# One turn of an output stage reordered: transpose inside the product, one broadcast compare, a normalisation moved to ScalarE

## The diff under test

In each turn from the second on, the transposes of tile i-1 go between chunks 12 and 13 of the product of tile i. ScalarE copies the transposed tile out before it waits for the residual of tile i. The eight compares that make `whose` become one compare of two broadcast operands. `ln2` is made by ScalarE as scale times x plus bias; VectorE makes the bias column.

```diff
@@ TensorE
-                t_y.on(product(i, 0, HCN))
-                if i >= 1:
+                if i >= 1:
+                    product(i, 0, 12)
                     turn(i - 1)
+                    t_y.on(product(i, 12, HCN))
+                else:
+                    t_y.on(product(i, 0, HCN))
                 if i >= 3:
                     lists(i - 3)
@@ ScalarE
+            def normed(i):
+                s.wait_ge(v_nm.sem, i + 1)
+                s_ln2.on(s.activation(ln2[:, i, :], x1[i % 3][:, :], AF.Identity, bias=stat["nm"][:, i:i + 1],
+                                      scale=rec2[:, i + 1, 1:2]))
+
             for i in range(NTOK):
+                if i >= 1:
+                    turned(i - 1)
                 s.wait_ge(v_s.sem, i + 1)
                 if i >= 1:
                     s.wait_ge(s_q2.sem, i)
                 s_q1.on(s.activation(junk[:, :], s_sb[i % 2][:, :], AF.Square, accum_out=stat["sq"][:, i:i + 1]))
-                if i >= 1:
-                    turned(i - 1)
                 roots(i)
                 if i >= 1:
                     scores(i - 1)
                 s.wait_ge(v_x1.sem, i + 1)
                 s.wait_ge(s_q1.sem, i + 1)
                 s_q2.on(s.activation(junk[:, :], x1[i % 3][:, :], AF.Square, accum_out=stat["sxq"][:, i:i + 1]))
+                if i >= 1:
+                    normed(i - 1)
             turned(NTOK - 1)
             roots(NTOK)
             scores(NTOK - 1)
+            normed(NTOK - 1)
@@ VectorE
-            def normed(i):
-                v_ln2.on(v.tensor_scalar(ln2[:, i, :], x1[i % 3][:, :], col("m2", i), rec2[:, i + 1, 1:2],
-                                         ALU.subtract, ALU.mult))
+            def bias(i):
+                v_nm.on(v.scalar_tensor_tensor(col("nm", i), col("m2", i), -1.0, rec2[:, i + 1, 1:2], ALU.mult, ALU.mult))
...
-                for k in range(KE):
-                    v_step.on(v.tensor_scalar(whose[i % 2][:, k, :], keyl[:, i, :], k8[:, k:k + 1], None, ALU.is_equal))
+                v_step.on(v.tensor_tensor(whose[i % 2][:, :, :], keyl[:, i, :].unsqueeze(1).broadcast_to([128, KE, NE]),
+                                          k8[:, :].unsqueeze(2).broadcast_to([128, KE, NE]), ALU.is_equal))
...
                 stream(i)
+                if i >= 1:
+                    bias(i - 1)
                 if i >= 3:
                     run(i - 3)
                 if i >= 1:
                     select(i - 1)
-                    normed(i - 1)
             variances(NTOK)
             reciprocals(NTOK)
+            bias(NTOK - 1)
             keys(NTOK - 2)
```

More of the change, by code:

```diff
@@ L172, in build @@
     s_q2 = signal("x1_squared")
-    v_ln2 = signal("ln2_made")
+    v_nm = signal("ln2_bias_made")
+    s_ln2 = signal("ln2_made")
     v_var2 = signal("two_variances_made")
@@ L531, in build @@
     x1T = [sb(sC, f"x1T{i}", [128, DC, 128]) for i in range(2)]
-    stat = {k: sb(sC, "c_" + k, [128, NTOK]) for k in ("sum", "sq", "ta", "sx", "sxq", "tb", "m2")}
+    stat = {k: sb(sC, "c_" + k, [128, NTOK]) for k in ("sum", "sq", "ta", "sx", "sxq", "tb", "m2", "nm")}
     var2 = sb(sC, "var2", [128, NTOK + 1, 2])
@@ L655, in _ @@
                 d_x1[i % 3].on(y.dma_start(x1_d[128 * i:128 * i + 128, :], x1[i % 3][:, :]), 16)
-                y.wait_ge(v_ln2.sem, i + 1)
+                y.wait_ge(s_ln2.sem, i + 1)
                 d_ln2.on(y.dma_start(ln2_d[128 * i:128 * i + 128, :], ln2[:, i, :]), 16)
@@ L815, in stream @@
                     v.wait_ge(s_q2.sem, i - 2)
-                    v.wait_ge(v_ln2.sem, i - 2)
+                    v.wait_ge(s_ln2.sem, i - 2)
                 v_x1.on(v.scalar_tensor_tensor(x1[i % 3][:, :], s_sb[i % 2][:, :], rec2[:, i, 0:1], xc[i % 4][:, :],
@@ L935, in _ @@
             run(NTOK - 1)
-            normed(NTOK - 1)
     sC.close()
```

## The computation

```python
x = x + _layernorm(_L0_attn_ref(_layernorm(x), ...))       # the output stage makes this x ("x1")
x = x + _layernorm(_L0_ffn_ref(_layernorm(x), ...))        # it also makes this inner norm ("ln2")
...
y = outputs * g_out @ W_out                                # end of _L0_attn_ref, K = 2048
return y + residual
...
logits = jnp.einsum('th,eh->te', x, gate_w)                # _gate: 32 experts, 4 groups, 8 chosen
scores = jax.nn.sigmoid(logits)
...
_, topk_idx = jax.lax.top_k(masked, TOP_K)
```

## The kernel as it stood

| | us |
|---|---|
| median of 3 runs | 2167.04 (2164.26 to 2378.01) |
| the profiled execution | 2166.53 |
| its span, slowest core | 2165.0 |
| output stage on that core: first product starts | 505.1 |
| last product's residual starts | 746.3 |
| last selection-dependent step (`widx`) | 783.56 |
| PE busy / DVE busy / ACT busy, whole span | 85% / 45% / 32% |

### Its profile

One profiled execution on the slowest core, in us unless ns is written; L12 is line 12 of the kernel. 1 busy time (PEld: TensorE's weight loads), 2 busy tenths in 40 slices (PEclk: granted clock), 3 DMA queues, 4 the chain that ended last, 5 costly groups with the idle time before them and its releaser, 6 DMA issues. The chain is left out here.

```text
span 2165.0 us, 32711 instructions; the slowest of 8 cores (2139.6 to 2165.0 us)
## 1 busy us (share of the span) xinstructions
PE 1835.0 (85%) x9891; PEld 911.9 (42%) x9891; DVE 964.6 (45%) x2237; ACT 703.3 (32%) x1021; POOL 798.6 (37%) x844
## 2 busy tenths in 40 slices
PE   4899999998888726599899799999997999897752
PEld 2444444443444413255444354454453455443320
DVE  5544444443666641133233233333332333168887
ACT  2422222222444412133233233333332333234432
POOL 0010000000465553255454354455453554346552
PEclk9999999998888757899999999999998999998985
DMA  8799999999997167967979889849768777799997
GB/s 208 99 132 126 123 125 121 124 117 138 155 184 159 55 148 198 257 184 203 268 192 269 245 199 271 243 136 237 218 153 251 182 197 225 210 327 319 324 329 262
DMA packets 137384, 428.26 MB, mean 198 GB/s; under 512 B 49758, under 2 KB 50151, under 8 KB 125696
## 3 DMA queue, kind: packets, MB, share of 16 engines
q0 software_dynamic: 98192, 293.08, 67.6%
q1 hardware_dynamic: 39024, 133.10, 16.9%
HBM read 1048.55 MB, written 155.21 MB: 556 GB/s over the span
## 5 line engine op out<-in xcount | busy, mean ns | idle before, releaser
L462 PE MATMUL pj<-xn_fm,wa 128*128 128x512 bf16 x2048 | 450.3, 383 | 7.2 <-ACT xn_fm L506 7.2
L1056 PE MATMUL pu<-big,xT 128*128 128x512 bf16 x1032 | 260.0, 398 | 86.4 <-DMA big<-pc,widx 86.1
L462 PEld LDWEIGHTS pj<-xn_fm,wa 128*128 128x128 bf16 x2048 | 201.9, 99 | 254.4 <-issue 18.3
L1182 DVE TENSOR_TENSOR hd<-sg,pu 128x512 bf16<-128x512 f32 x159 | 109.5, 689 | 397.2 <-PE pu L1056 289.4
L1069 PE MATMUL pyy<-big,hT 128*128 128x512 bf16 x1032 | 249.8, 386 | 3.8 <-DVE hT L1173 3.8
L1115 ACT ACTIVATE ys<-pyy 128x512 f32<-128x512 f32 x159 | 94.9, 597 | 486.2 <-PE pyy L1069 395.7
L1046 PE MATMUL pg<-big,xT 128*128 128x512 bf16 x1032 | 245.5, 381 | 3.1 <-ACT xT L1109 2.5
L972 POOL DMA_INDIRECT xg<-ln,xidx x159 | 160.0, 1006 | 219.8 <-PE pxt L1036 197.3
L578 POOL DMA_INDIRECT big<-wf,widx x129 | 127.7, 990 | 201.4 <-PE pu L1056 139.8
L1141 DVE COPY ys<-pyy 128x512 f32<-128x512 f32 x159 | 110.0, 692 | 172.2 <-PE pyy L1069 138.3
L1235 POOL DMA_INDIRECT big<-y,slot x128 | 145.3, 1135 | 109.3 <-DVE big L1412 68.2
(11 more groups left out here) (220 smaller groups left out, 2119.6 us busy)
## 6 DMA issues: line engine op xcount, KB each, us to landing
y<-ys SPq DMA_DIRECT2D x159, 512.0 KB
pc<-wp POOLq DMA_DIRECT2D x48, 1024.0 KB
big<-x SPq DMA_DIRECT2D x32, 512.0 KB, 12.1
wa<-wa POOLq DMA_DIRECT2D x16, 1024.0 KB, 36.6
xc<-x SPq DMA_DIRECT2D x16, 512.0 KB, 16.3
x<-x SPq DMA_DIRECT2D x16, 512.0 KB
out<-big SPq DMA_DIRECT2D x16, 512.0 KB
big<-wout POOLq DMA_DIRECT2D x4, 1024.0 KB, 24.6
```

What stands on the lines that cost most here:

```text
L462: last = t.matmul(pj[n % 6][:, :], wa[hc % 3][:, kc, k, :], xn_fm[:, kc, tt * 512:(tt + 1) * 512], start=(kc == 0), stop=(kc == DC - 1))
L1056: last = t.matmul(pu[:, :], xT[k % 2][:, c, :], wb[l][:, 4096 + 512 * c:4608 + 512 * c], start=(c == 0), stop=(c == DC - 1))
```

## Timing with the edit

Run time went down by 1.1%.

| | before | after |
|---|---|---|
| median of the runs, us | 2167.35 (4 runs, lowest 2164.26) | 2147.7 (4 runs, lowest 2134.79) |
| ratio | | 0.989, 95% interval 0.9849 to 0.9931 |
| the profiled execution, us | 2166.53 | 2144.36 |
| its span, slowest core | 2165.0 (core 0) | 2142.8 (core 1) |
| first product to last residual, mean of 8 cores (lowest to highest) | 240.8 (239.6 to 241.7) | 221.4 (217.4 to 225.4) |

The ratio leaves out disturbed executions, in which the cores of a die ran at a lower clock. The kernel is faster by 1.1%, clear of noise, and about half of what was forecast. The profiles put the gain where it was expected: the output stage is 22 us shorter (19.4 in its turns, 2.8 in its tail), the first expert product starts as long after it as before, and the experts take as long as they did (on core 0, 1055.3 us before and 1054.4 after).

A forecast was written before the change was run, and what follows sets the result against it. TensorE was taken to set the output stage's pace, with VectorE not the limit. 2167 us less 37 (copy wait), less 3 (tail), less some 6 (clock), plus about 3 (new waits) gave 2124 us, range 2102 to 2141.

The forecast's parts named there:

- plus about 3 for new waits: Output stage: faster turns would add about 3 us of new waits to the kernel's time.
- full queues as the way to no gain: Output stage: faster turns meet full DMA queues, residual-load waits give all back, experts' first weights come later; 2175 us.
- the wait for the copy was on the path: Output stage: TensorE's 37.8 us of waiting for the transposed tile's copy goes, about 37 of it on the path.
- the clock: Output-stage product: without idle time before the logits TensorE's clock may stay up, up to 3 us a turn; some 6 counted.
- VectorE's lighter list counts only in the tail: Output stage: compares (21.2 us) and normed rows (13.0 us) leave VectorE, saving some 3 us, only after the last product.

## Review

### Why the prediction was wrong

Forecast were 2124 us and a range of 2102 to 2141; measured were 2147.7, a ratio of 0.989 (0.9849 to 0.9931), so 1.1% faster. Where the turns below are given in total, over 200 us, it is the time from the first product of the output stage to its last residual, as the mean of eight cores.

**The main cause of the measured outcome.** TensorE's wait for the copy of the transposed tile, 37.8 us over the stage, is gone, and the single turns that nothing else holds fell from 14.7 to 16.4 us to 12.2 to 14.4. But GpSimd issues one precast (a cast of expert weights to bf16 by DMA, ahead of their use) per turn in the first twelve turns, and a shorter turn brings that DMA work at a higher rate than the DMA engines, or the HBM behind them, work it off; the runs do not tell these two apart. The queues, full already at the start of the stage, stay full, loads and stores of the turn land late, and the turns in the middle of the stage take 16 to 20 us. With the same twelve precasts merely spread over sixteen turns the turns fell from 221.4 to 203.8 us in total, against 240.8 before the change. So the full queues gave back 17.6 us of a gain of 37.

**Wrong, and the step that failed: the term "plus about 3 for new waits".** The forecast saw a DMA share of 1.00 in the stage and named full queues as the way to no gain, at 2175 us, but charged only 3 us for new waits in the sum. They cost 17.6 us by the kernel with the precasts spread, and 18.5 by one whose precasts were plain copies of 1 MB, without the read of float32 and the cast (202.9 us against 221.4). The trace of the kernel before could have told it: once the backlog of the stage before was gone, between 640 and 660 us, the DMA share on the slowest core of before was 0.82 with turns of about 15.5 us, so a turn with a precast brings about 12.7 us of DMA work, an estimate (another core, at 0.77 there, gives about 12). Turns of 12.2 us cannot work off that and a backlog too. The Trainium skill, in "DMA: Bandwidth & Descriptors", section "Queues, rings and completion order", says that each DMA engine takes turns between the queues that have work, a packet at a time. No run here shows the taking of turns itself; they show that one queue's loads are slowed by what another queue carries, for loads of 512 KB by SyncE's queue took 22.7 us in the median beside GpSimd's precasts and 4.8 us beside the plain copies.

**Right in kind, not shown in size: the wait for the copy was on the path.** The forecast took 37 us off for the removal of this wait. With the order alone changed, the turns fell from 240.8 to 225.8 us with the queues full. With the whole change and the precasts spread they fell by 37.0, but these 37 also hold what the lighter list of VectorE and the clock brought; the order alone with the precasts spread was not run, so that the number is the same is in part luck.

**Right for the old order, wrong for the new: VectorE's lighter list counts only in the tail.** The forecast left the compares and the normed rows out of the turns, since VectorE was busy only 12.35 of 20 us, and gave them 3 us in the tail, after the last product. With those parts alone the turns took 240.8 us as before and the tail 34.8 in place of 37.3: 2.5 us. Behind the new order they count in the turns too: without them the turns took 225.8 us, with them 221.4, and the last five, which wait for no DMA, 13.84 and 12.99 us each in the mean. Once TensorE's wait was gone, VectorE's list, with its own waits, set the pace of such turns.

**Not separated: the clock.** The forecast took 6 us off for it. The granted clock from 540 to 680 us rose from 0.83 before to 0.86 after, both on core 1; over the stage the product's busy time on that core fell from 142.7 to 130.6 us and the mean of a logit matmul from 334 to 304 ns. The clock is not up all the time: in one late turn the first 24 matmuls of the product take 7.03 us, 0.29 each, and the last 8 take 1.89, 0.24 each. How much of TensorE's 12 us became time of the kernel no run shows. For the turns the forecast counted 37 for the wait and 6 for the clock; with the queues' part taken away by the spread precasts, the two and the lighter list together were worth 37.0. Put right by the measured waits, 2167 less 37, less 3, plus 18 is 2145, with nothing for the clock; this sum is made after the fact.

**Not seen at all: that the wait would move and not vanish.** The longest new waits were VectorE's for the loads of x tiles, which the residual needs, and the obvious mend was to issue these loads earlier. With them issued earlier the turns took 222.5 us, and with VectorE waiting for none but the first tile 221.9; the time stood then at the buffer of `x1`, whose store lands as late as the loads did (22.0 us of waiting on one core with the loads issued earlier, where it had been 0.4). The name on the longest wait was only the first in a row of transfers that share one limit.

### What to carry to other kernels

When a change shortens a loop turn, list what each turn issues to the DMA engines and divide by the new length: a background transfer tied to the turn speeds up with it. If the share of DMA is near 1.00 before the change, expect a part of the gain to be lost there. Here an earlier issue only passed the wait to the next transfer, and spacing out the background transfers helped, since there was idle DMA time later in the stage. A lighter list on an engine that was not the limit was worth nothing in the turns until the limit was moved, and some 0.9 us a turn after it was.

### What the runs showed that was not expected

- Four turns without a precast, of sixteen, were enough: with the same bytes an x tile landed in 9.7 us in the median in place of 22.7, and VectorE waited for no load and no store of a tile but the first load.
- A compare of 128x256 elements with both operands broadcast took 0.42 us, where eight of 128x32 took 1.32 us from first to last. The elements are as many, so most of the eight's time seems to go with the number of instructions; the two are different operations, and no run here compares them at one size.
- ScalarE made the normed row in 1.23 us, where VectorE took 0.82, and the trace shows no computing engine waiting for it: it followed ScalarE's last square of the turn.
